# Gated expert values laid out as high, rest, high; the first norm before the bias factors; one block's routing closer together; block 2's sums later

## The chip, the core and the metric

The kernel runs on one core of one Trainium2 chip. Time is device time in microseconds from start to end of one execution. TensorE (PE) multiplies, VectorE (DVE), ScalarE (ACT) and GpSimd (POOL) compute, SyncE (SP) only issues transfers here. The queues run on their own and meet at semaphores.

## The reference, cut to what matters

The input is 16 sequences of 256 tokens with 128 values. Two mixture-of-experts stages stand around a first attention; a dense stage, a windowed attention and another dense stage follow.

```python
def _L0_ffn_ref(hidden_states, router_w, expert_bias, w_gate, w_down, w_gate_shared, w_down_shared):
    ...
    logits = x @ router_w.T + expert_bias[None, :]
    probs = jax.nn.sigmoid(logits)
    top_w, top_idx = jax.lax.top_k(probs, TOP_K)
    top_w = top_w / (jnp.sum(top_w, axis=-1, keepdims=True) + 1e-09)
    top_w = top_w * ROUTED_SCALE
    combine = combine.at[jnp.arange(T)[:, None], top_idx].set(top_w)
    h1 = jax.nn.silu(jnp.einsum('th,eih->eti', x, w_gate))
    h1w = h1 * combine.T[:, :, None]
    routed = jnp.einsum('eti,ehi->th', h1w, w_down)
    shared = jax.nn.silu(x @ w_gate_shared.T) @ w_down_shared.T
    return (routed + shared).reshape(B, S, H)
...
    x = x + 0.5 * _L0_ffn_ref(_layernorm(x, axis=-1), ...)
    x = x + _L0_attn_ref(_layernorm(x, axis=-1), ...)
    x = x + 0.5 * _L0_ffn_ref(_layernorm(x, axis=-1), ...)
    x = x + 0.5 * _L1_ffn_ref(_layernorm(x, axis=-1), ...)
    x = x + _L1_attn_ref(_layernorm(x, axis=-1), ...)
    x = x + 0.5 * _L1_ffn_ref(_layernorm(x, axis=-1), ...)
```

Each token goes to the 8 best of 160 experts. The first attention has 16 heads of 8 and subtracts alpha times the distance from its scores, the second looks at windows of 32 keys. `alpha` is softplus of a decay per head; its factors are the "bias factors" of the title.

## The kernel before

All 4096 tokens stay in SBUF as 8 blocks of 4 tiles of 128 tokens (`xs_all`). The stages, with the stretches of the trace in which they lie:

1. **Set-up, routing and scatter, 0 to 405 us.** For each block `route(0, b)` normalises (VectorE's chain of small steps, `norm`, L1210 to L1225), multiplies with the router, takes the 8 best experts of each token, computes each token's row in a buffer in HBM sorted by expert (`idx_all`, L1307), and then the weights (`weight`, 32 instructions of L1314). `scatter` on POOL issues 32 indirect DMAs per block (L526), which write the normalised rows to `xg`. The expert weights come in 12 chunks between the blocks (`weights`): SP loads (L452) into one of three stages, ScalarE casts to half precision (L979), VectorE subtracts and keeps the rest (L1196).
2. **Experts, 405 to 669 us, and again 1477 to 1738 us.** Rows are handled in 416 tiles of 128 rows, each of one expert, in 104 groups of 4. For group i, TensorE forms the gate product (L654, L656), VectorE adds its halves (L1361), ScalarE takes a tanh (L1030), VectorE forms the gated value `hu` (L1371). ScalarE writes its half-precision value twice, side by side (`hh`, L1037), VectorE writes the rest twice (`hl`, L1379). TensorE turns both (L668), ScalarE and VectorE copy the turned tiles (L1045, L1388), TensorE multiplies with the down weights (L681), ScalarE copies the result (L1052) and SP stores it. The down weights have the high part in partitions 0 to 63 and the rest in 64 to 127, so each product of a turned tile forms both. In one pass of its loop TensorE does the gate product of group i, turns group i-3 and multiplies group i-5; between them its queue loads the tiles' expert numbers into registers (L640). POOL gathers rows back (L540) and VectorE sums a token's 8 rows (`combine`, L1413 to L1422), one tile at a time.
3. **First attention with the second routing, 669 to 1477 us,** 128 pairs of (batch, head) units: `maximum` on VectorE (L1458), scores on TensorE, the exponential on ScalarE, and `divide` (L1469, L1472) on VectorE. Block s is routed (`route(1, s)`) after its attention. At the end POOL scatters blocks 6 and 7.
4. **Second attention with the dense stages, 1738 us to the end.**

The order of the work on every engine is one list, made when the kernel is built: `at(stage, *when)` gives each slot of a stage a position, counted in pairs of the attention, and `Order.run` sorts them (a slot that finds both shared PSUM banks taken is moved later). Every engine walks the same list and does its own part of each slot, in order. In `route`, slots 0 to 4 are the norm and the transposes, 5 and 7 the logits, 9 and 10 the selection, 12 and 14 the ranks up to the indices, 16 and 17 the weights, 18 what closes the block. Block s starts at w = 16 s.

The set-up: POOL writes zeros and constants (9 counts of `setup_pool`), then the products with `alpha` (L505, L509, L511: counts 10 to 12). VectorE computes the decay factors, two memsets (6 counts of `setup_dve`) and the cast of the third table of constants `conb` (L1186, count 7), which lies in the first weight stage until then. TensorE and VectorE wait for all 12 and 7 before anything else. SP waits for the same counts before its first weight load.

```python
                if c >= NSTAGE:
                    sp.wait_ge(w_done, c - NSTAGE + 1)
                else:
                    sp.wait_ge(setup_dve, 7)
                    sp.wait_ge(setup_pool, 12)
```

## Time and profile before

| | us |
|---|---|
| median of 3 runs | 2476.57 |
| lowest, highest | 2475.33, 2489.15 |
| the profiled execution | 2477.13 |
| its span in the trace | 2475.3 |

| stretch, us | PE busy | DVE busy | ACT busy | POOL busy | granted PE clock |
|---|---|---|---|---|---|
| 405 to 669 (experts) | 193.5 | 214.2 | 211.9 | 47.3 | 0.96 |
| 669 to 1391 (first attention) | 597.3 | 484.8 | 344.7 | 390.8 | 0.88 |
| 1391 to 1477 (last scatters) | 12.3 | 43.5 | 5.5 | 62.1 | 0.50 |
| 1477 to 1738 (experts) | 193.8 | 215.7 | 211.0 | 48.4 | 0.96 |
| 1738 to 1806 (start of the second attention) | 34.8 | 32.3 | 19.0 | 48.4 | 0.60 |
| 1806 to 2475 | 550.8 | 361.3 | 380.6 | 156.7 | 0.89 |

A stretch's busy times say which engine has room, not what sets its length: an instruction can wait for another queue, and a queue can spend time on register loads that count as idle. VectorE's instructions overlap a little, so the next one starts before the time of the one before it has run out. Times in timelines count from the start of the span. "Idle before, releaser" is inferred from semaphores; where the engine named was long done, it was something else.

### The profile page before, as it was taken

The numbers are of one execution on the slowest core, as the hardware profiler recorded it, in microseconds if no ns is written. First come the engines' busy times: TensorE is split into PE (matmuls) and PEld (weight loads), VectorE is DVE, ScalarE is ACT, GpSimd is POOL, SyncE is SP. The second block draws the span as 40 slices with busy tenths as digits, with TensorE's granted clock in tenths as the row PEclk, the third lists the DMA queues.
The fourth block names the chain that finished last, engine by engine and source line by source line (L and its number), as shares of the span: only waits on it lengthen the run. The fifth ranks groups of instructions, "written<-read, shape, count | busy, mean of one in ns | idle before, by whom it ended". The sixth has DMA issues, their size and how long they took to land.

```text
span 2475.3 us, 48403 instructions
## 1 busy us (share of the span) xinstructions
PE 1658.4 (67%) x16306; PEld 1059.8 (43%) x16306; DVE 1634.1 (66%) x5099; ACT 1237.1 (50%) x2223; POOL 1044.5 (42%) x1041
## 2 busy tenths in 40 slices
PE   1212213777689887887897517777568788888886
PEld 1111112555435444444444315555345555555554
DVE  5787883778745768668567748788464564655443
ACT  1211113887745544444553208888346656565654
POOL 4777773014256466766255460052662523320000
PEclk7555556999979898899898759999678988899998
DMA  9624215999711111111011039999210101100000
GB/s 377 243 104 144 90 47 115 220 213 241 183 38 44 35 44 42 50 47 43 18 35 34 28 73 217 218 239 214 80 43 20 36 23 30 31 19 5 6 6 10
DMA packets 381005, 229.47 MB, mean 93 GB/s; under 512 B 240736, under 2 KB 355552, under 8 KB 379104
## 3 DMA queue, kind: packets, MB, share of 16 engines
q1 hardware_dynamic: 348000, 159.19, 27.1%
q0 software_dynamic: 32768, 67.17, 9.2%
q8 instruction: 142, 2.33, 0.4%
q14 instruction: 95, 0.78, 0.1%
HBM read 54.29 MB, written 117.44 MB: 69 GB/s over the span
## 4 chain that ended last, share of the span: by engine, by line
PE 37%; DVE 27%; POOL 13%; issue 13%; ACT 8%; DMA 1%; DVEq 1%; SPq 0%; ACTq 0%; POOLq 0%
POOL xg L526 12%; PE bank L681 4%; DVE nmax L1458 3%; PE bank L712 3%; PE two_k L802 3%; DVE rarea L1314 3%; PE bank L841 3%; PE two_q L770 3%; PE bank L931 2%; PE two_k L654 2%; PE bank L919 2%; DVE arena L1388 2%; PE two_q L778 2%; PE two_k L814 2%; ACT arena L1045 2%
## 5 line engine op out<-in xcount | busy, mean ns | idle before, releaser
L540 POOL DMA_INDIRECT yk<-yg,idx_all x512 | 498.3, 973 | 805.9 <-DVE xs_all L1422 366.0
L526 POOL DMA_INDIRECT xg<-rarea,idx_all x512 | 530.0, 1035 | 325.6 <-DVE idx_all L1307 172.3
L1458 DVE TENSOR_REDUCE nmax<-two_q 128x4 f32<-128x1024 f32 (+1 forms) x256 | 261.8, 1023 | 251.5 <-PE two_q L778 248.9
L1118 ACT ACTIVATE arena<-two_k 128x1024 f32<-128x1024 f32 (+1 forms) x256 | 221.1, 864 | 251.8 <-PE two_k L820 246.3
L1361 DVE TENSOR_REDUCE arena<-two_k 128x256 f32<-128x512 f32 x208 | 143.8, 691 | 157.3 <-PE two_k L656 154.8
L572 PE MATMUL bank<-con,xn 128*128 128x128 f32 x128 | 29.0, 368 | 248.2 <-ACT xn L991 242.1
L654 PE MATMUL two_k<-wg,arena 128*128 x832 | 125.4, 233 | 76.1 <-DMA arena<-xg 75.1
L681 PE MATMUL bank<-wd,arena 128*128 x1664 | 137.2, 225 | 51.9 <-DVE arena L1388 31.0
L1314 DVE SCALAR_TENSOR_TENSOR rarea<-rarea,s 128x160 bf16<-128x160 f32 x512 | 166.7, 382 | 3.8
L1030 ACT ACTIVATE arena<-arena 128x256 f32<-128x256 f32 x208 | 86.9, 418 | 143.7 <-DVE arena L1361 133.5
L991 ACT ACTIVATE xn<-xs_all,ln 128x128 f32<-128x128 f32 x128 | 52.5, 482 | 209.2 <-DVE ln L1225 205.5
L802 PE MATMUL two_k<-con,alphaI 128*128 128x256 f16 x1024 | 150.3, 296 | 4.8 <-ACT arena L1118 4.8
L1037 ACT CAST arena<-arena 128x512 f16<-128x512 f32 x208 | 128.7, 619 | 45.6 <-DVE arena L1371 44.2
L1110 ACT ACTIVATE arena<-bank,con 128x128 f16<-128x128 f32 x256 | 80.2, 364 | 142.0 <-PE bank L789 141.1
L712 PE MATMUL bank<-xT,parx 128*128 128x512 f32 x224 | 144.4, 731 | 8.1 <-DVE rarea L1524 4.6
L1379 DVE TENSOR_TENSOR arena<-arena 128x512 f16<-128x512 f32 x208 | 142.4, 685 | 0.0
L681 PEld LDWEIGHTS bank<-wd,arena 128*128 128x128 f16 x1664 | 97.6, 99 | 89.4 <-issue 85.3
L770 PE MATMUL two_q<-con,alphaI 128*128 128x256 f16 x512 | 85.8, 295 | 66.9 <-DVE nmax L1458 66.9
L814 PE MATMUL two_k<-arena,con 32*128 32x256 f16 (+2 forms) x1280 | 128.7, 246 | 0.0
L802 PEld LDWEIGHTS two_k<-con,alphaI 128*128 128x128 f16 x1024 | 106.6, 107 | 51.4 <-issue 32.9
L668 PE MATMUL two_q<-con,arena 128*128 128x128 f16 x832 | 82.1, 222 | 69.3 <-ACT arena L1045 54.9
L654 PEld LDWEIGHTS two_k<-wg,arena 128*128 128x128 f16 x832 | 82.4, 99 | 105.1 <-issue 83.5
(171 smaller groups left out, 3960.0 us busy)
## 6 DMA issues: line engine op xcount, KB each, us to landing
yg<-arena SPq DMA_DIRECT2D x208, 256.0 KB
xg<-yk SPq DMA_DIRECT2D x52, 512.0 KB, 11.8
arena<-wdown SPq DMA_DIRECT2D x8, 1280.0 KB, 6.0
xg<-rarea,idx_all POOLq DMA_INDIRECT x512, 2.2
yk<-yg,idx_all POOLq DMA_INDIRECT x512
arena<-wgate SPq DMA_DIRECT2D x4, 1280.0 KB, 14.4
arena<-xg SPq DMA_TRANSPOSE x208
xs_all<-x SPq DMA_DIRECT2D x8, 256.0 KB, 8.8
```

The lines of the kernel that those rows point to most:

```text
L526: nc.gpsimd.indirect_dma_start(xg, bass.IndirectOffsetOnAxis(idx_all[:, b, c:c + 1], 0), xrow[:, b % 2, t, :], None).then_inc(scattered[b ...
L540: nc.gpsimd.indirect_dma_start(yk[:, n % YBUF, k, :], None, yg[0:needed(s) * XG * P, :], bass.IndirectOffsetOnAxis(idx_all[:, s, c:c + 1], ...
L654: nc.tensor.matmul(e_g[g % 2][:, t * P:(t + 1) * P], xh, w[:, bass.ds(e, P)], start=(t == 0), stop=False, skip_group_check=True)
L681: mm = nc.tensor.matmul(e_y[g % 2][:, t * D:(t + 1) * D], hT[:, g % 2, h, t * P:(t + 1) * P], w[:, bass.ds(e, P)], start=(t == 0 and h == ...
L712: nc.tensor.matmul(b_f[k][:, :], wq[:, n * P:(n + 1) * P], mid, start=True, stop=False, skip_group_check=True).then_inc(fill_full[k], 1)
L770: nc.tensor.matmul(b_q[j][:, qt * 256:qt * 256 + keys], lhs, rhs, start=(qt == 0), stop=False, skip_group_check=True)
L802: nc.tensor.matmul(b_k[j][:, kt * SEQ:(kt + 1) * SEQ], alphaI[:, half, h, :], c16("nd")[:, (1 - kt) * P:(3 - kt) * P], start=(kt == 0 and ...
L814: nc.tensor.matmul(b_k[j][:, c:c + nq], c16("ones", rows), nmaxT2[rows, K % 2, q0:q0 + nq], start=False, stop=False, skip_group_check=True)
L1118: nc.scalar.activation(pbuf[:, i:i + 2, 0:COLS[a]], two_k[:, :, 0:COLS[a]], ACT.Exp).then_inc(exp_done, 1)
L1314: ins = nc.vector.scalar_tensor_tensor(out=dump[:, k, :], in0=slot_[:, t, :], scalar=s8[:, t, k:k + 1], in1=probs[:, t, :], op0=ALU.is_equ ...
L1361: nc.vector.tensor_reduce(hs[:, g % 2, :, :], halves.rearrange("p t h n -> p t n h"), AX.X, ALU.add).then_inc(hs_ready, 1)
L1458: nc.vector.tensor_reduce(nmax[:, k % 2, c:c + 64].rearrange("p (j c) -> p j c", j=2)[:, :, 0:QT], two_q[:, :, :].rearrange("p j (t k) -> ...
```

## The change

Four edits:

- **Gated values.** `hh` and `hl` become one buffer `hhl` with three parts of 64 columns per tile: high, rest, high. ScalarE writes parts 0 and 2 in one instruction, VectorE writes part 1 only, half of what it wrote. TensorE turns parts 0 and 1 as one tile and parts 1 and 2 as the other, so that the second has the rest on top and the high value below; the sum of the four products is the same. TensorE now waits for both engines before the first turn, and ScalarE for the second turn before it writes again.
- **First norm.** VectorE and TensorE wait for counts 6 and 9 in place of 7 and 12. The cast of `conb` moves into VectorE's part of the first weight chunk, which comes after block 0's routing. TensorE waits for 12 and 7 when it enters the first attention. SP's waits are unchanged.
- **Block 6's second routing** gets positions closer together (0.5 in place of 0.82 between slots) and a little earlier, and its scatter's four slots lie at w + 34 and 0.9 apart.
- **Block 2's sums** in the second attention move from -8, -3, 0 and 3.5 to -2, 0.5, 2.8 and 5.

```diff
--- before.py
+++ after.py
@@ -140,11 +140,12 @@
             timed += at(("proj", a, s), *((3, 4.2, 4.9, 5.3, 5.7, 0.55) if s == 1 else
                                           (w - 15.2, w - 14, w - 13.2, w - 12.7, w - 12.2, 0.6)))
             timed += at(("out", a, s), w + 21.6, 0.5)
-            timed += at(("route", 1, s), w + 24, w + 25.3, w + 26.2, 0.82)
-            timed += at(("scatter", 1, s), w + 40.5, 3.5)
+            timed += at(("route", 1, s), *((w + 23.8, w + 25, w + 25.8, 0.5) if s == BLOCKS - 2 else
+                                           (w + 24, w + 25.3, w + 26.2, 0.82)))
+            timed += at(("scatter", 1, s), *((w + 34, 0.9) if s == BLOCKS - 2 else (w + 40.5, 3.5)))
         else:
             if s >= 2:
-                timed += at(("combine", a, s), *((-8, -3, 0, 3.5) if s == 2 else (w - 42.6, 3)))
+                timed += at(("combine", a, s), *((-2, 0.5, 2.8, 2.2) if s == 2 else (w - 42.6, 3)))
             timed += at(("ffn", 0, s), *((0.2, 1.2, 1.9, 0.33) if s == 1 else (7.2, 8.3, 9, 0.4) if s == 2 else
                                          (w - 32.4, w - 31.2, w - 30.45, 0.5)))
             timed += at(("proj", a, s), *((8.2, 9.2, 9.7, 10.1, 10.5, 0.38) if s == 1 else
@@ -313,8 +314,8 @@
         hs = carve(arena, 36864, 2 * XG * INTER).rearrange("p (i t n) -> p i t n", i=2, t=XG)
         th = carve(arena, 12288, 2 * XG * INTER).rearrange("p (i t n) -> p i t n", i=2, t=XG)
         hu = carve(arena, 14336, 2 * XG * INTER).rearrange("p (i t n) -> p i t n", i=2, t=XG)
-        hh = carve(arena, 16384, 2 * XG * P, F16).rearrange("p (i t c n) -> p i t c n", i=2, t=XG, c=2)
-        hl = carve(arena, 18432, 2 * XG * P, F16).rearrange("p (i t c n) -> p i t c n", i=2, t=XG, c=2)
+
+        hhl = carve(arena, 16384, 2 * XG * 3 * INTER, F16).rearrange("p (i t c n) -> p i t c n", i=2, t=XG, c=3)
         hT = carve(arena, 20480, 2 * 2 * XG * P, F16).rearrange("p (i h n) -> p i h n", i=2, h=2)
         ye = carve(arena, 24576, YST * XG * D).rearrange("p (i n) -> p i n", i=YST)
 
@@ -560,8 +561,8 @@
         def _(pe):
             pe.wait_ge(consts_in, 48)
             pe.wait_ge(params_in, 16)
-            pe.wait_ge(setup_pool, 12)
-            pe.wait_ge(setup_dve, 7)
+            pe.wait_ge(setup_pool, 9)
+            pe.wait_ge(setup_dve, 6)
 
             def turn(stage):
                 k, n = use(*stage, "xT")
@@ -659,14 +660,14 @@
 
                 def turn_h(i):
                     g = l * XGROUPS + i
-                    for dst, src, made, copied, done in ((e_hh, hh, hh_ready, hTh_ready, hh_turned),
-                                                         (e_hl, hl, hl_ready, hTl_ready, hl_turned)):
-                        pe.wait_ge(made, g + 1)
+                    pe.wait_ge(hh_ready, g + 1)
+                    pe.wait_ge(hl_ready, g + 1)
+                    for dst, c, copied, done in ((e_hh, 0, hTh_ready, hh_turned), (e_hl, 1, hTl_ready, hl_turned)):
                         if g >= 2:
                             pe.wait_ge(copied, g - 1)
                         for t in range(XG):
                             mm = nc.tensor.transpose(dst[g % 2][:, :].bitcast(F16)[:, t * P:(t + 1) * P],
-                                                     src[:, g % 2, t, :, :].rearrange("p c n -> p (c n)"), c16("ident"))
+                                                     hhl[:, g % 2, t, c:c + 2, :].rearrange("p c n -> p (c n)"), c16("ident"))
                         mm.then_inc(done, 1)
 
                 def down(i, experts_in):
@@ -749,6 +750,9 @@
                 mm.then_inc(fill_full[k], 1)
 
             def attention(a):
+                if a == 0:
+                    pe.wait_ge(setup_pool, 12)
+                    pe.wait_ge(setup_dve, 7)
                 def unit(u):
                     s, n = u // UNITS, u % UNITS
                     b, h = n // HEADS, n % HEADS
@@ -1033,8 +1037,8 @@
                     g = l * XGROUPS + i
                     act.wait_ge(hu_ready, g + 1)
                     if g >= 2:
-                        act.wait_ge(hh_turned, g - 1)
-                    nc.scalar.copy(hh[:, g % 2, :, :, :], hu[:, g % 2, :, :].unsqueeze(2)
+                        act.wait_ge(hl_turned, g - 1)
+                    nc.scalar.copy(hhl[:, g % 2, :, 0:3:2, :], hu[:, g % 2, :, :].unsqueeze(2)
                                    .broadcast_to([P, XG, 2, INTER])).then_inc(hh_ready, 1)
 
                 def copy_high(i):
@@ -1183,12 +1187,15 @@
                                            op0=ALU.max, op1=ALU.add).then_inc(setup_dve, 1)
             for n in range(2):
                 nc.vector.memset(b_o[:, :] if n == 0 else full0, 0.0).then_inc(setup_dve, 1)
-            nc.vector.tensor_copy(conb[:], stage[0][:, 0:CONSTSB["_all"][1]]).then_inc(setup_dve, 1)
-            dve.wait_ge(setup_dve, 7)
-            dve.wait_ge(setup_pool, 12)
+            dve.wait_ge(setup_dve, 6)
+            dve.wait_ge(setup_pool, 9)
 
             def weights(c):
                 yield 0
+                if c == 0:
+                    dve.wait_ge(consts_in, 48)
+                    nc.vector.tensor_copy(conb[:], stage[0][:, 0:CONSTSB["_all"][1]]).then_inc(setup_dve, 1)
+                    dve.wait_ge(setup_dve, 7)
                 dve.wait_ge(w_hi, c + 1)
                 src = stage[c % NSTAGE]
                 if c < GATE_CHUNKS:
@@ -1376,8 +1383,7 @@
                     dve.wait_ge(hh_ready, g + 1)
                     if g >= 2:
                         dve.wait_ge(hl_turned, g - 1)
-                    nc.vector.tensor_tensor(hl[:, g % 2, :, :, :], hu[:, g % 2, :, :].unsqueeze(2)
-                                            .broadcast_to([P, XG, 2, INTER]), hh[:, g % 2, :, :, :],
+                    nc.vector.tensor_tensor(hhl[:, g % 2, :, 1, :], hu[:, g % 2, :, :], hhl[:, g % 2, :, 0, :],
                                             ALU.subtract).then_inc(hl_ready, 1)
 
                 def copy_low(i):
```

## Rows read from the trace of the kernel before

**Rows 1.** The page, part 1: busy us of each engine, share of the span, instructions.

```profile
PE 1658.4 (67%) x16306; PEld 1059.8 (43%) x16306; DVE 1634.1 (66%) x5099; ACT 1237.1 (50%) x2223; POOL 1044.5 (42%) x1041
```

**Rows 2.** Line L526, first phase (ns min/median/max, first and last start); POOL timeline.

```profile
L526 POOL DMA_INDIRECT xg<-rarea,idx_all x256: 957/962/3182, 48.2 to 401.6; - x128
...
92.62 1.04 POOL L526 DMA_INDIRECT xg<-rarea,idx_all  x1 [0.30 <-issue]
```

**Rows 3.** Timeline (start us, us, engine line), the set-up and the first norm.

```profile
10.91 3.60 POOL L505 TENSOR_TENSOR arena<-con,alpha 128x2048 f32<-128x2048 f32 x1 [5.74 <-DVE alpha L1182]
11.55 3.30 DVE L1186 CAST conb<-arena 128x608 bf16<-128x608 f32 x1
14.58 2.02 POOL L509 CAST alphaI<-arena 128x2048 f16<-128x2048 f32 x1
16.68 4.05 POOL L511 TENSOR_TENSOR alphaI<-arena,alphaI 128x2048 f16<-128x2048 f32 x1
20.82 0.87 DVE L1210 BATCH_NORM_STATS2 stats<-xs_all 128x6 f32<-128x128 f32 x4 [5.97 <-issue]
22.66 0.16 DVE L1221 TENSOR_TENSOR ln<-ln 128x4 f32<-128x4 f32 x1
```

**Rows 4.** Timeline of SP, ACT and DVE, from routing block 0 to block 1's indices.

```profile
46.01 1.05 SPq L452 DMA_DIRECT2D arena<-wgate  x1
55.47 2.33 ACT L979 CAST wg<-arena 128x2560 f16<-128x2560 f32 x1 [21.55 <-DMA arena<-wgate]
61.07 2.82 DVE L1196 TENSOR_TENSOR wg<-arena,wg 128x2560 f16<-128x2560 f32 x1
88.76 0.18 DVE L1307 TENSOR_SCALAR idx_all<-s 128x32 int32<-128x32 f32 x1
```

**Rows 5.** Line L452, window 145 to 420 us: time from a weight load's issue to landing.

```profile
DMA to landing us min/median/max: 5.8/6.0/7.2
```

**Rows 6.** Instruction groups, 470 to 660 us, by form (busy us, mean ns).

```profile
L1379 DVE TENSOR_TENSOR arena<-arena 128x512 f16<-128x512 f32 x76 | 52.1, 685 | 0.0
L1371 DVE SCALAR_TENSOR_TENSOR arena<-arena 128x256 f32<-128x256 f32 x76 | 31.6, 416 | 0.0
```

**Rows 7.** Timeline of one group of expert tiles; the register loads, 480 to 560 us.

```profile
525.18 0.69 DVE L1379 TENSOR_TENSOR arena<-arena 128x512 f16<-128x512 f32 x1
526.50 0.69 DVE L1361 TENSOR_REDUCE arena<-two_k 128x256 f32<-128x512 f32 x1 [0.63 <-PE two_k L656]
527.01 0.38 PE L668 MATMUL two_q<-con,arena 128*128 128x128 f16 x4 [0.55 <-ACT arena L1045]
...
L640 PEldq TENSOR_LOAD <-etab x65: 327/357/821, 479.4 to 559.6; - x65
```

**Rows 8.** Timeline of DVE, PE and POOL at the end of the first attention.

```profile
1361.54 1.23 DVE L1458 TENSOR_REDUCE nmax<-two_q 128x4 f32<-128x1024 f32 x1 [0.92 <-PE two_q L778]
1388.93 0.18 DVE L1307 TENSOR_SCALAR idx_all<-s 128x32 int32<-128x32 f32 x1
1390.00 0.38 DVE L1314 SCALAR_TENSOR_TENSOR rarea<-rarea,s 128x160 bf16<-128x160 f32 x1
1391.42 2.05 PE L886 MATMUL bank<-parx,arena 128*128 128x128 f32 x8 [0.77 <-ACT arena L1142]
1400.80 0.69 DVE L1489 TENSOR_TENSOR xs_all<-bank,xs_all 128x512 f32<-128x512 f32 x1
1404.20 0.87 DVE L1210 BATCH_NORM_STATS2 stats<-xs_all 128x6 f32<-128x128 f32 x4
...
1431.14 0.96 POOL L526 DMA_INDIRECT xg<-rarea,idx_all  x1 [0.41 <-DVE idx_all L1307]
```

**Rows 9.** Timeline of DVE and PE, the first pairs of the second attention.

```profile
1797.52 0.28 DVE L1413 TENSOR_SCALAR ysum<-yk,w_all 128x128 f32<-128x128 f32 x1 [1.68 <-DMA yk<-yg,idx_all]
1803.68 0.82 DVE L1458 TENSOR_REDUCE nmax<-two_q 128x4 f32<-128x640 f32 x1
...
1805.50 1.12 PE L572 MATMUL bank<-con,xn 128*128 128x128 f32 x4 [8.51 <-ACT xn L991]
```

## The prediction

> **What bounds the kernel now.** I read the page first. TensorE is busy for 67% of the span and VectorE for 66%, GpSimd for 42% [rows 1]: no engine is the limit of the whole, so each edit has to be priced in its own stage. I then read POOL's timeline and the groups of instructions stage by stage, and last the timelines of the few places that the edits touch.
>
> In the first phase (routing of eight blocks, scatter of their rows) POOL issues 256 indirect DMAs from 48.2 us to 401.6 us, one behind another with 0.30 us between them; block 1's first is at 92.62 [rows 2], so a block takes 44.4 us and the phase ends 354 us after POOL's first scatter. What moves this phase is the moment at which a block's indices are ready, and only if POOL has to wait for it. Block 1's are written at 88.76 to 88.94 [rows 4]: 3.7 us before POOL wants them.
>
> In the expert phases (two, of 104 groups of four tiles) the view to read is one group's timeline. The reader should see that VectorE idles 0.63 us before its reduction, for TensorE's gate product; that the differences are written from 525.18 to 525.87, and TensorE starts to turn that group's values only at 527.01 [rows 7], 1.1 us later. The same row names ScalarE's copy as releaser, but that copy's turn was long past: between the products TensorE's queue loads tile numbers into registers, 65 loads of 327 to 821 ns in 80 us [rows 7]. So TensorE's own queue paces the group, not VectorE.
>
> At the end of the first attention VectorE makes block 6's 32 weights from 1390.00 to 1400.80, and only then takes block 7's attention output (L1489) and starts block 7's norm at 1404.20; its indices release POOL at 1431.14 after a wait of only 0.41 us, that is, block 6's scatter ended there too [rows 8]. At the start of the second attention VectorE waits 1.68 us for a gather, sums one tile, normalises block 1 and comes to the second pair's maximum at 1803.68; TensorE has then waited 8.51 us at 1805.50 [rows 9].
>
> **The change part by part.** The sum is made against the profiled execution: its span of 2475.3 us plus the 1.8 us around it is 2477.1 us, 0.5 us above the median of the runs shown (2476.57).
>
> *Gated values as high, rest, high.* VectorE's L1379 writes 256 columns in place of 512: 685 ns becomes about the 416 ns of L1371, which is as wide [rows 6]. That is 0.27 us in each of 208 groups, 56 us of VectorE's time. ScalarE still writes 512 columns, TensorE still turns 8 tiles and multiplies 8. The cover for my price of nothing is the 0.63 us for which VectorE idles per group. The new wait is in TensorE's queue: the turn of the high values now waits for the rest as well, with the down product and the next gate product queued behind it. The rest is there 1.1 us before the turn begins [rows 7], so it costs nothing in the steady stretch; where a tile of sums sits in VectorE's order, TensorE waits for the rest today already, and the shorter L1379 (0.27 us earlier) and the turn of the high values that no longer overlaps that wait (four transposes, at most the 0.38 us of their row [rows 7], less because they overlap the next four) cancel. I take -0.5 us for both phases. Ends: -56 if VectorE paced the loop, +79 if every group waited for its four transposes (208 times 0.38 us).
>
> *First norm not held by the bias factors.* The cast L1186 leaves the front and the norm no longer waits for POOL's L505, L509 and L511, which end at 20.73. It can start at about 11.7, where the cast started, in place of 20.82 [rows 3]: 9.1 us earlier, if POOL does not disturb it. But it then runs beside those three. The one VectorE instruction that the trace shows beside a POOL computation, the cast, took 3.30 us for 608 columns and ended 0.34 us after L505 did [rows 3]: it was held until POOL was through. This is the nearest row, and I take it for the norm's arithmetic from its first scalar step on (two such steps stand ahead of L1221, so about 13.1 with a start at 11.7), but not for the statistics. The first step then waits until 14.51 (L505's end), the next until L509 ends, L1221 until L511 ends, about 20.9, against 22.66 before: the norm gains G = 1.8 us. If only steps with one input are held, L1221 runs at 16.9 and G = 5.8; if none is, G = 9.1; if the statistics are held too, G is about 0.
> The Trainium skill (SBUF — State Buffer, Who interferes with whom) states that VectorE and GpSimd share a pair of ports as an exclusive lock, and that a VectorE instruction with two inputs in SBUF contends with a GpSimd instruction that reads SBUF. The cast's row agrees with a lock; no row of before shows a two-input instruction against it. By the rule G is 1.8; by the row alone it may be up to 5.8.
>
> The cast is not gone, it is moved into the first weight chunk, behind the whole of block 0's routing, and SP's first weight load waits for it (the count 7). This is what is late next. Before, that load was issued at 46.01, ScalarE cast it from 55.47 and VectorE subtracted at 61.07 without waiting [rows 4]. Now VectorE comes to it at about 61.0 - G, where its subtraction stood before, and there follow, in line: the cast and its semaphore 0.5; SP's issue 0.1; landing 6.0, the median of loads in a quiet queue [rows 5]; ScalarE's cast 2.33 [rows 4] and 0.1; so the subtraction starts 9.1 us later than it would have, and block 1's norm, routing and indices stand behind it in VectorE's queue. Block 1's indices come at 88.94 + 9.1 - G = 98.0 - G, and POOL starts on them 0.3 us later [rows 2] at 98.3 - G, in place of 92.62. With G = 1.8 that is 96.5: +3.9 us. With G = 5.8 it is 0, with 9.1 it is -3.4, with 0 it is +5.7. From there POOL is back to back again, so the whole phase ends later by as much. The loads for block 2's zeros queue behind the same wait on SP; they are wanted 40 us later and cost nothing.
>
> *Block 6's routing closer together.* In VectorE's order the last steps of routing 6 move from positions 132 to 135 of the attention's pairs to 128 to 130, its logits and selection from 124.7-130 to 123.3-127, and its 32 scatter DMAs from 136.5-147 to 130-133. Nothing is removed. The 10.8 us of weights [rows 8] now lie before the last divisions and not between block 7's output and its use; three pairs' maxima and the last three divisions come behind VectorE work instead. Laying the instructions in the new order behind pair 125's maximum at 1361.54 [rows 8] with their old durations, VectorE is busy almost without a gap up to the last division near 1394.5 (an estimate), and the output product's chain follows it uncovered: before, it ran from the last division, right behind block 6's indices at 1389.1, to L886's end at 1393.5 [rows 8], 4.4 us without VectorE's own steps, call it 5. L1489 starts near 1399.6. Of the 3.4 us between L1489 and the norm, twice 0.69 us are L1489 and its sister; the other 2 us, owner and weight steps, are already done. Block 7's norm starts about 3 us earlier than 1404.20. Block 6's indices are ready some 9 us earlier, so POOL is free in time. I take -3. Ends: -7, the most if L1489 met no weights, and +3, if the maxima held up make TensorE's pairs wait.
>
> *Block 2's sums later.* The first two tiles of sums move from positions -8 and -3 to -2 and 0.5, the last two from 0 and 3.5 to 2.8 and 5. The first is still summed when its gather lands, since nothing stands between. The second now lies between block 1's norm and the second maximum, long gathered. So VectorE no longer waits 1.68 us there, and the norm stands before the tile: the second maximum comes 1.7 us earlier and the norm 4 us (the wait and the tile, which is some 2.4 of the 6.2 us from L1413 to the maximum) [rows 9]; TensorE's third pair, which needs the norm's transposes and the maximum, comes 2 to 3 us earlier. One more tile of 2.4 us lies inside the attention, and POOL's later gathers, which wait for freed buffers, start some us later; VectorE's idle time, of which the 34% left beside its busy time [rows 1] is the mean, covers most of it. I take -2; ends -4 and +4.
>
> **Sum.** 2477.1 + 3.9 - 3 - 2 - 0.5 = 2475.5 us.
>
> **Rivals.**
> *The port leaves small instructions alone.* The cast has 608 columns, the norm's steps have 4; if they slip through, G is 5.8 to 9.1, the first phase comes out at 0 to -3.4, and the time at 2468 to 2472. For it: the cast is far the longer instruction, and what held it may need its length. Against it: no row shows a small step getting past a POOL computation.
> *VectorE paces the experts.* Then 0.27 us a group shows: up to -56, 2420 us; with a tenth to a third of the groups, 2458 to 2470. Against: the 0.63 us of idle time [rows 7].
> *The turn waits (slower).* If TensorE reaches the turn before the rest is written, each group pays 0.38 us: 79 us over 208, 2556 us. It decides from the point at which the rest comes over 1.1 us later relative to the turn; only the groups behind a tile of sums are near it.
> *The moved work lands on the attentions (slower).* Held maxima at the tail (+3) and late gathers at the second start (+4) in place of the gains, beside +3.9: 2477.1 + 3.9 + 7 = 2488 us.
> *Nothing of it reaches the end.* Phase and tail cancel within the noise; that is the forecast's own neighbourhood.
>
> **How the numbers follow.** Forecast with its neighbours (2471 to 2481) 0.52; small instructions free 0.17; part of the groups gain 0.10; all groups gain 0.05; the turn waits 0.03; moved work on the attentions 0.13. The likeliest is 2475.5. The range 2461 to 2488 leaves out most of the last-named expert cases. A measurement of this kernel can tell about 1% (25 us) from no change: faster than 2452 only if most groups gain, 0.06; slower than 2501 only if the turn waits in most, 0.04; within it 0.90.
>
> **What would show it.** In the changed kernel's trace: L1379's successor at about 416 ns with VectorE idling 0.9 us before each reduction and the same 2.5 us between groups; the first norm's scalar steps starting right behind the ends of L505, L509 and L511; VectorE idle some 9 us before the first subtraction of weights, and POOL idle 5 to 6 us before block 1's scatter; L1489 near 1399.6 shifted by the phase before it; the gather wait of 1.68 us gone. I am wrong if groups come closer together than before, if POOL never waits between blocks 0 and 1, or if block 7's norm starts later relative to the last attention pair.

## Result and the profile after

The changed kernel takes 2457.14 us (median of 4 runs, 2456.47 to 2459.81) against 2479.06 us of the kernel before (4 runs beside them, 2475.33 to 2489.15): a ratio of 0.9913, 95% interval 0.9895 to 0.9931. That is 0.9% faster; the forecast was 2475.5 us with a range of 2461 to 2488, so the time lies 4 us below the range. The profiled execution has a span of 2458.0 us (before 2475.3). Line numbers shift by 1 to 8 in the changed file: L668 is now L669, L1379 is L1386, L526 is L527, L1458 is L1464, L1489 is L1495. Single executions far out (6098 us of run 3, 2583 and 5549 us of the kernel before) are left out of the medians and ratios below.

Engines, from the page (columns as in [rows 1]). VectorE lost 52 us of busy time, but the span lost 17:

```profile
PE 1676.1 (68%) x16306; PEld 1072.2 (44%) x16306; DVE 1581.8 (64%) x5099; ACT 1219.5 (50%) x2223; POOL 1040.8 (42%) x1041
```

Where the time went, by milestones read from the two timelines (us from the span's start; the last column is the change of each stretch, and rounding can move it by 0.1):

| milestone | before | after | stretch |
|---|---|---|---|
| last scatter DMA of the first phase starts | 401.6 | 406.9 | +5.3 |
| first gate product of expert phase 1 | 407.5 | 412.8 | 0 |
| last copy of its results starts | 668.6 | 656.3 | -17.6 |
| first maximum of attention 1 | 703.5 | 691.2 | 0 |
| its last maximum | 1368.4 | 1366.9 | +10.7 |
| last scatter DMA behind it | 1471.1 | 1466.8 | -2.7 |
| first gate product of expert phase 2 | 1476.7 | 1472.6 | +0.1 |
| last copy of its results starts | 1736.1 | 1716.1 | -15.9 |
| first maximum of attention 2 | 1795.0 | 1774.2 | -0.9 |
| its last maximum | 2428.8 | 2410.7 | +2.8 |
| end of the span | 2475.3 | 2458.0 | +0.8 |

So the whole gain, 33.5 us, lies in the two expert phases, where I had priced 0.5, and the other stretches give 16 us of it back (not all by the other edits: see the section on the clock). The expert phases in the view by windows (window, length, then busy us of TensorE, its weight loads, VectorE, ScalarE, GpSimd; granted clock, DMA share, GB/s), before and after:

```profile
407.50:668.60 261.10, 193.53 (x2496) 146.93 (x2496) 213.88 (x463) 211.46 (x416) 47.29 (x48) 0.97 1.06 219
1476.70:1736.10 259.40, 193.96 (x2496) 147.42 (x2496) 214.13 (x463) 210.43 (x415) 48.36 (x48) 0.96 1.07 220
```

```profile
412.80:656.30 243.50, 194.53 (x2496) 150.19 (x2496) 186.13 (x462) 201.98 (x415) 46.98 (x48) 0.95 1.16 234
1472.60:1716.10 243.50, 193.98 (x2496) 148.14 (x2496) 187.61 (x463) 202.13 (x416) 46.79 (x48) 0.96 1.15 235
```

TensorE's work is the same and its clock within 0.02; a group takes 2.34 us (243.5 / 104) in place of 2.51.

The set-up of the changed kernel (timeline; compare [rows 3]). The norm starts at 11.77, and three of its steps last until a GpSimd computation ends (at 14.62, 16.60 and 20.73): 13.20 + 1.45 = 14.65, 14.88 + 1.73 = 16.61, 16.84 + 3.91 = 20.75. Undisturbed, such a step takes 0.16 or 0.17 us. The first of the three has one input, the other two have two:

```profile
11.02 3.60 POOL L506 TENSOR_TENSOR arena<-con,alpha 128x2048 f32<-128x2048 f32 x1 [5.85 <-DVE alpha L1186]
13.20 1.45 DVE L1225 TENSOR_SCALAR ln<-mv 128x4 f32<-128x4 f32 x1
14.68 1.92 POOL L510 CAST alphaI<-arena 128x2048 f16<-128x2048 f32 x1
14.88 1.73 DVE L1228 TENSOR_TENSOR ln<-ln 128x4 f32<-128x4 f32 x1
16.68 4.05 POOL L512 TENSOR_TENSOR alphaI<-arena,alphaI 128x2048 f16<-128x2048 f32 x1
16.84 3.91 DVE L1230 SCALAR_TENSOR_TENSOR ln<-ln 128x4 f32<-128x4 f32 x1
20.79 0.16 DVE L1228 TENSOR_TENSOR ln<-ln 128x4 f32<-128x4 f32 x1
```

And what the moved cast did to the first weights (compare [rows 4] and [rows 2]):

```profile
58.59 0.48 DVE L1197 CAST conb<-arena 128x608 bf16<-128x608 f32 x1
59.09 0.34 SPq L453 DMA_DIRECT2D arena<-wgate  x1
66.05 2.32 ACT L983 CAST wg<-arena 128x2560 f16<-128x2560 f32 x1 [34.61 <-DMA arena<-wgate]
68.48 2.83 DVE L1203 TENSOR_TENSOR wg<-arena,wg 128x2560 f16<-128x2560 f32 x1 [9.42 <-ACT wg L983]
...
96.90 0.96 POOL L527 DMA_INDIRECT xg<-rarea,idx_all  x1 [8.35 <-DVE idx_all L1314]
```

GpSimd idles 8.35 us between the scatters of blocks 0 and 1 where it waited for nothing before.

### The profile page after: what moved, and what is told of

Its sections match the earlier page's. It is cut to its first block, busy times and chain, and to the rows that moved or that the text cites. A ratio compares the mean times of both kernels' runs of the same rounds, so it can differ in the third digit from the quotient of the medians.

```text
span 2458.0 us, 48201 instructions
## 1 busy us (share of the span) xinstructions
PE 1676.1 (68%) x16306; PEld 1072.2 (44%) x16306; DVE 1581.8 (64%) x5099; ACT 1219.5 (50%) x2223; POOL 1040.8 (42%) x1041
## 4 chain that ended last, share of the span: by engine, by line
PE 39%; DVE 25%; POOL 13%; issue 11%; ACT 8%; DMA 3%; SPq 1%; DVEq 0%; ACTq 0%; POOLq 0%
POOL xg L527 13%; PE bank L713 4%; DVE nmax L1464 3%; PE two_k L806 3%; PE bank L682 3%; PE bank L845 3%; DVE rarea L1321 3%; PE two_q L774 3%; DMA yg<-arena 2%; PE bank L935 2%; PE bank L923 2%; PE two_q L782 2%; PE two_k L655 2%; PE two_k L818 2%; PE two_q L669 2%
## 5 line engine op out<-in xcount | busy, mean ns | idle before, releaser
L527 POOL DMA_INDIRECT xg<-rarea,idx_all x512 | 528.9, 1033 | 337.6 <-DVE idx_all L1314 182.8
L1464 DVE TENSOR_REDUCE nmax<-two_q 128x4 f32<-128x1024 f32 (+1 forms) x256 | 261.6, 1022 | 255.5 <-PE two_q L782 253.0
L1056 ACT COPY arena<-bank 128x512 f32<-128x512 f32 x208 | 122.7, 591 | 28.2 <-DMA yg<-arena 26.6
L669 PE MATMUL two_q<-con,arena 128*128 128x128 f16 x832 | 83.3, 224 | 77.8 <-ACT arena L1049 34.7
L818 PE MATMUL two_k<-arena,con 32*128 32x256 f16 (+2 forms) x1280 | 131.6, 250 | 0.0
L573 PEld LDWEIGHTS bank<-con,xn 128*128 128x128 f32 x128 | 19.3, 186 | 245.5 <-ACT xn L995 214.3
```

Source lines behind the costliest of these rows:

```text
L527: nc.gpsimd.indirect_dma_start(xg, bass.IndirectOffsetOnAxis(idx_all[:, b, c:c + 1], 0), xrow[:, b % 2, t, :], None).then_inc(scattered[b ...
L818: nc.tensor.matmul(b_k[j][:, c:c + nq], c16("ones", rows), nmaxT2[rows, K % 2, q0:q0 + nq], start=False, stop=False, skip_group_check=True)
L1464: nc.vector.tensor_reduce(nmax[:, k % 2, c:c + 64].rearrange("p (j c) -> p j c", j=2)[:, :, 0:QT], two_q[:, :, :].rearrange("p j (t k) -> ...
```

## Why the expert phases became faster

Two explanations fit the result. **Theory Q**: TensorE's own queue paces the group, as the prediction read it, and the edit shortened that queue: the kernel before has two wait instructions there per group for its transposes, one ahead of each four, the changed kernel has one, ahead of all eight (in the whole group three in place of four). **Theory V**: VectorE's shorter instruction did it.

Views of single lines, 480 to 560 us (some 32 groups before, some 35 after; ns min/median/max, first and last start). The wait instructions and the register loads of tile numbers, before (L666) and after (L667, L641; the loads of before are in [rows 7]):

```profile
L666 PEldq EVENT_SEMAPHORE  x64: 51/51/51, 482.0 to 559.5; - x64
```

```profile
L667 PEldq EVENT_SEMAPHORE  x35: 51/51/51, 480.9 to 557.7; - x35
L641 PEldq TENSOR_LOAD <-etab x71: 327/332/787, 480.5 to 559.7; - x71
```

Two waits a group became one. The median load of 357 ns in this window is no mark of the kernel before: over the whole run it is 333 ns there and 332 ns in the changed kernel. The Trainium skill (Perfetto Trace Analysis, Identifying Dependency Chains) says that an instruction which waits for several engines may get event-semaphore instructions ahead of it with the additional waits; the traces agree: before, each set of transposes waited for two semaphores, and each had such an instruction (64 in 32 groups).

In the timeline of one group the effect can be read: from the first weights of the transposes to the first weights of the down product 0.76 us before (526.98 to 527.74), 0.63 us after (527.78 to 528.41).

```profile
526.98 0.24 PEld L668 LDWEIGHTS two_q<-con,arena 128*128 128x128 f16 x4 [0.67 <-issue]
...
527.74 0.26 PEld L681 LDWEIGHTS bank<-wd,arena 128*128 128x128 f16 x3 [0.29 <-issue]
```

```profile
527.78 0.24 PEld L669 LDWEIGHTS two_q<-con,arena 128*128 128x128 f16 x4 [0.38 <-ACT arena L1041]
...
528.41 0.11 PEld L682 LDWEIGHTS bank<-wd,arena 128*128 128x128 f16 x2 [0.17 <-issue]
```

The register load (about 0.33 us) stands in the queue between the transposes and the down product. The trace has it start while the transposes still run, and the wait in their middle puts it off: in the median group of 440 to 640 us the load starts 0.18 us behind the first weights of the transposes in the kernel before and 0.05 us behind them in the changed one, while from its end to the first weights of the down product it is 0.25 us in both. What the wait costs by itself is settled by the runs. Before each, what was expected of it, as recorded.

**Run 1: only the merged wait.** The kernel before, with

```diff
-                    for dst, src, made, copied, done in (... hh_ready ..., ... hl_ready ...):
-                        pe.wait_ge(made, g + 1)
+                    pe.wait_ge(hh_ready, g + 1)
+                    pe.wait_ge(hl_ready, g + 1)
+                    for dst, src, copied, done in (...):
```

> The kernel before with one edit: TensorE waits for both halves of the gated values ahead of the eight transposes, in place of once ahead of each four; VectorE still writes 512 columns. Theory Q (TensorE's queue paces the group, and the wait of its own between the two sets of transposes delayed the register load behind them by about 0.2 us a group): the expert phases shorten like those of the changed kernel, by 13 to 17 us each, and the time is 2445 to 2453 us (before 2479). Theory V (VectorE's shorter instruction made the gain): the expert phases stay at 261 and 259 us, and the time is 2479.

Measured: 2450.32 us, ratio to before 0.9883 (0.9859 to 0.9907). Windows of its two expert phases:

```profile
407.70:653.30 245.60, 194.50 (x2496) 148.75 (x2496) 215.81 (x466) 200.71 (x416) 49.22 (x48) 0.95 1.17 233
1465.30:1705.70 240.40, 193.43 (x2496) 149.16 (x2496) 214.28 (x466) 202.80 (x416) 48.73 (x48) 0.95 1.15 238
```

VectorE is as busy as before (215 us), and the phases are about as short as in the changed kernel: 15.5 and 19.0 us less than before. The register load starts 0.05 us behind the first weights of the transposes, as in the changed kernel. Theory Q holds. This kernel has none of the other edits, and its median is about 7 us below the changed one's (0.9883 against 0.9913 of before, with intervals that overlap).

**Run 2: the wait back in the middle.** The changed kernel, with one more wait, for a count that has been reached, ahead of the second four transposes:

```diff
+                        if c == 1:
+                            pe.wait_ge(hl_ready, g + 1)
                         if g >= 2:
                             pe.wait_ge(copied, g - 1)
```

> The changed kernel with one edit: a second, long satisfied wait for the rest stands again between the two sets of four transposes, so that it becomes an instruction of its own in TensorE's queue; VectorE still writes 256 columns. Theory Q: the expert phases go back to 257 to 262 us each and the time to 2485 to 2492 us (changed kernel 2457). Theory V: they stay at 243.5 each, time 2457. If both parts matter half: some 2473.

Measured: 2486.3 us, ratio to before 1.0025 (1.0004 to 1.0046). The phases are back at the length of before with VectorE at the low busy time of after:

```profile
412.70:672.00 259.30, 192.16 (x2496) 146.67 (x2496) 186.99 (x466) 211.48 (x416) 46.40 (x48) 0.97 1.08 221
1483.30:1742.40 259.10, 192.89 (x2496) 147.52 (x2496) 187.04 (x466) 210.44 (x416) 46.36 (x48) 0.96 1.06 221
```

The load is put off to 0.18 us again. A wait that waits for nothing costs (259.3 - 243.5) / 104 = 0.15 us a group here, 31 us in all; the later start of the load, 0.12 us, is most of it.

**Run 3: VectorE wide again.** The changed kernel, with the rest written twice (high, rest, high, rest):

```diff
-                    nc.vector.tensor_tensor(hhl[:, g % 2, :, 1, :], hu[:, g % 2, :, :], hhl[:, g % 2, :, 0, :],
+                    nc.vector.tensor_tensor(hhl[:, g % 2, :, 1:4:2, :], hu[...].broadcast_to([P, XG, 2, INTER]), hhl[:, g % 2, :, 0:3:2, :],
```

> The changed kernel with VectorE writing 512 columns again (the rest twice, as high, rest, high, rest), TensorE's merged waits kept. Theory Q: the instruction takes 685 ns again, the expert phases stay at 243.5 us each, within 3, time 2457 to 2462. Theory V: each of 208 groups pays up to 0.27 us, the phases go back to 257 to 262, time 2485 to 2492.

Measured: 2454.11 us, ratio 0.9911 (0.989 to 0.9932), as the changed kernel; the instruction took 686 ns (417 in the changed kernel) and the phases 247.2 and 244.8 us, the first 0.7 us outside the 3 us that I allowed:

```profile
L1386 DVE TENSOR_TENSOR arena<-arena x36: 684/686/693, 479.9 to 559.9; 128x512 f16<-128x512 f32 x36
```

The three runs settle it: the merged wait made the gain; the shorter VectorE instruction, which the edit seems to be about, made none that these runs can tell. In the seven profiles with the expert loop of the changed kernel a phase takes 238 to 245 us; the two with the merged wait and the wide instruction (runs 1 and 3) give 240 to 247.

## What bounds the groups now

**Run 5: one register load a group.** If the queue paces the groups, a load less should show. The changed kernel, keeping the tile numbers from the gate product for the down product:

```diff
-                    if i >= 5:
-                        to_down = experts_of(i - 5)
...
-                        down(i - 5, to_down)
+                        down(i - 5, held.pop(i - 5))
```

> The changed kernel with the tile numbers of a group loaded into TensorE's registers once, for its gate product, and kept there for its down product five groups later, in place of a second load between gate product and transposes. Theory Q (the loads in TensorE's queue pace the group): the idle time of about 0.39 us between the last gate product's weights and the transposes goes from each group, up to 81 us of 208 groups; with VectorE (1.8 us busy in a group of 2.3) and the queues' hand-overs next, I expect 215 to 230 us a phase in place of 243.5 and 2400 to 2435 us. Rival D (the DMA engines, whose share of busy time is 9 tenths or more in these phases, are what now bounds a group): the phases stay within 3 us of 243.5, time 2452 to 2460.

Measured: 2455.6 us, ratio 0.9902 (0.9883 to 0.992); phases of 239.2 and 243.3 us, inside the 238 to 245 of the loop with two loads. The load is gone from the queue (36 in place of 71), and the time is not. The granted clock was a little lower, 0.91 and 0.92 in place of 0.95 and 0.96. In the waits, 413 to 652 us (total, times, longest), ScalarE's copy of the results now waits for the store of earlier ones, and TensorE's down product for that copy:

```profile
ACT arena L1054 <- DMA yg<-arena: 32.3, 33, 2.4
PE bank L682 <- ACT arena L1054: 22.7, 22, 2.4
```

The same wait is absent in the kernel before and 13.6 us in the changed one, over the same window:

```profile
ACT arena L1056 <- DMA yg<-arena: 13.6, 22, 1.7
```

**Runs 11 and 12: half the store.** In the second expert phase only two of a group's four tiles of results are stored, once in the kernel with one load and once in the kernel before (the other half of this output is left out). The first phase, with whole stores, is the comparison within the same execution:

```diff
+                        kept = XG // 2 if l == 1 else XG
-                        sp.dma_start(yg_store[i - XAHEAD], ye[...])
+                        sp.dma_start(yg_store[i - XAHEAD][:, 0:kept, :], ye[...][:, 0:kept, :])
```

> The kernel with one register load a group, in whose second expert phase only two of the four tiles of each group's result are stored (half of the bytes of that DMA; this part of the output is left out). Rival D of the run with one load (the DMA engines bound a group there): the second phase falls from 243 to 205 to 225 us while the first stays at 239 to 243. If the DMAs are not the limit: both stay at 239 to 243.

> The kernel before, in whose second expert phase only two of the four tiles of each group's result are stored (this part of the output is left out). Theory Q (TensorE's queue paced the groups of the kernel before, the DMAs were no limit there): the second phase stays at 255 to 260 us. If the DMAs already took part of it: 240 to 250.

Second phases of the one (upper) and of the other:

```profile
1477.60:1704.60 227.00, 189.11 (x2496) 149.49 (x2496) 189.52 (x465) 193.03 (x416) 46.27 (x48) 0.96 1.02 193
```

```profile
1472.40:1725.20 252.80, 195.52 (x2496) 150.41 (x2496) 214.21 (x465) 207.94 (x416) 50.30 (x48) 0.95 0.88 174
```

With one load the phase falls from 243.3 to 227.0, short of the 205 to 225 expected, while the first phase takes 244.8; in the kernel before it falls from 259.4 to 252.8, between the two bands I had written, and the first phase takes 257.6. So the queue had most of it before and the transfers a small part. How they had it is not shown: ScalarE hardly waited for stores in that kernel (0.4 us in 1475 to 1705 us). Once the wait is merged, the stores take part in holding the loop: 231 to 240 GB/s is what these phases reached with whole stores. Half the bytes did not free it: in the second phase of run 11 ScalarE still waits 21.8 us for stores, and why the phase still takes 227 us (193 GB/s) stays open.

## The first norm and the late weights

**Run 6: this edit undone** in the changed kernel (cast in the front, all of GpSimd's factors waited for).

> The changed kernel with the edit of the first norm alone undone: the cast stands in the front again, the norm waits for all of GpSimd's bias factors. Theory (the late first weight load costs more than the early norm gains): first scatter at 48.2 in place of 45.7, but the last one of the first phase at 401.6 in place of 406.9; time 5.3 us below the changed kernel, 2452. Rival (the 5 us do not reach the end): 2457.

Measured: 2448.59 us, ratio 0.9874 (0.9852 to 0.9897). First scatter at 48.1, last at 401.1. The edit costs 5.8 us at that milestone (401.1 to 406.9); the medians stand 8.5 us apart, the ratios 0.0039 (some 10 us) with intervals that just overlap, so the milestone is the better measure. Both are more than the 5.3 us expected.

**Run 4: the cast in the shadow of the first norm.** VectorE idles behind the norm until the logits come; the cast goes there:

```diff
                 yield from norm(stage)
+                if l == 0 and b == 0:
+                    nc.vector.tensor_copy(conb[:], ...).then_inc(setup_dve, 1)
+                    dve.wait_ge(setup_dve, 7)
```

> The changed kernel with the cast of the bfloat16 constants done by VectorE right behind the first norm's last step, where VectorE waits for ScalarE and TensorE anyway, in place of behind the whole of block 0's routing. Theory (late first weight load): the load is issued near 43.5 us again, block 1's indices come at about 87, POOL never waits between blocks 0 and 1, the last scatter starts at 399 in place of 406.9, and the time is 7.8 us below the changed kernel: 2449. Rival (what POOL waits for is something else in block 1's routing, or the 8 us are taken back by the table and the first expert loads): POOL still idles before block 1's scatter, or the last scatter comes early and the time stays within 2 us of 2457.

Measured: 2447.91 us, ratio 0.9878 (0.9855 to 0.99). First scatter at 45.8, last at 399.7. The weights are loaded and subtracted in time:

```profile
45.94 1.06 SPq L453 DMA_DIRECT2D arena<-wgate  x1
...
58.71 2.82 DVE L1200 TENSOR_TENSOR wg<-arena,wg 128x2560 f16<-128x2560 f32 x1
...
88.30 0.96 POOL L527 DMA_INDIRECT xg<-rarea,idx_all  x1 [0.30 <-issue]
```

So the late load was the cause: it costs 7.2 us at the last scatter (399.7 to 406.9), the early norm by itself is worth 1.9 (401.6 to 399.7), and the edit as made nets the +5.3. It was half a good one.

## Block 6's routing and its scatter

The pairs 120 to 127 of the first attention, from maximum to maximum, take 31.7 us in place of 25.5. Windows before and after; VectorE's busy time in them rises from 11.2 to 19.3 us, and the instructions from 17 to 48:

```profile
1343.00:1368.40 25.40, 23.80 (x222) 13.41 (x223) 11.24 (x17) 11.58 (x21) 14.08 (x15) 0.87 0.12 42
```

```profile
1335.20:1366.90 31.70, 28.90 (x271) 16.07 (x271) 19.28 (x48) 16.39 (x27) 6.40 (x7) 0.90 0.05 17
```

Behind them 2.7 us come back. The timeline of the changed kernel shows where the rest stayed (compare [rows 8]):

```profile
1342.46 0.96 POOL L527 DMA_INDIRECT xg<-rarea,idx_all  x1 [0.30 <-issue]
1373.50 0.96 POOL L527 DMA_INDIRECT xg<-rarea,idx_all  x1 [30.08 <-DVE idx_all L1314]
...
1394.07 0.87 DVE L1217 BATCH_NORM_STATS2 stats<-xs_all 128x6 f32<-128x128 f32 x4
...
1422.05 0.18 DVE L1314 TENSOR_SCALAR idx_all<-s 128x32 int32<-128x32 f32 x1
```

Block 7's norm starts 27.2 us behind the last maximum, in place of 35.8, but that maximum itself comes 6.2 us later in its block. Counted from the maximum of pair 120, which the edit does not move, the norm starts at 58.9 us in place of 61.2, so 2.3 us are gained, near the 3 that I gave it. The last scatter starts at 131.6 in place of 128.1 by the same count, 3.5 us later: the loss lies in GpSimd's queue. GpSimd stood 30 us for block 6's indices with 24 of block 5's 32 DMAs done: the new positions (130 and 130.9 for block 6's first two tiles) lie ahead of block 5's last tile (131). Those eight DMAs move behind the last maximum, and GpSimd comes to block 7 at 1427.3, 5 us after its indices are there.

**Run 7: the edit undone** in the changed kernel.

> The changed kernel with block 6's routing and scatter in the first attention back at their old places. Theory: the pairs 120 to 127 take 6.2 us less, the way from the last maximum to the last scatter 2.8 us more (102.7 in place of 99.9), time 3.4 us below the changed kernel: 2453 to 2454. Rival (the prediction's: the edit gains about 3 us at the tail and costs nothing ahead of it): 2460.

Measured: 2450.35 us, ratio 0.9884 (0.9863 to 0.9905). Pairs 120 to 127 take 25.5 us, and from the last maximum to the last scatter it is 103.0: both milestones as expected, so the edit costs 6.2 - 3.1 = 3.1 us. The time fell by more than expected: the medians are 6.8 us apart.

**Run 9: block 5's scatter wholly ahead of block 6's.** The changed kernel, with

```diff
-            timed += at(("scatter", 1, s), *((w + 34, 0.9) if s == BLOCKS - 2 else (w + 40.5, 3.5)))
+            timed += at(("scatter", 1, s), *((w + 35.5, 0.5) if s == BLOCKS - 2 else (w + 40.5, 3.5)))
```

> The changed kernel with the start of block 6's scatter moved so that all four tiles of block 5's scatter stand ahead of it in GpSimd's order (in the changed kernel block 5's last tile stands behind two of block 6's). Theory (GpSimd idled 30.1 us for block 6's indices with block 5's last eight DMAs in its queue, and those eight end up behind the last maximum): the idle time before block 6's first DMA falls to about 20 us, block 7's scatter is released by its indices again and not by the end of block 6's, and the last scatter starts 94 to 96 us behind the last maximum in place of 99.9; time 5 us below the changed kernel, 2452. Rival (block 7's indices themselves come later, or GpSimd's order does not matter): 99.9 and 2457.

Measured: 94.1 us from the last maximum to the last scatter, as expected, and block 7's scatter is released by its indices, after a wait, at the second of these rows:

```profile
1374.82 0.96 POOL L527 DMA_INDIRECT xg<-rarea,idx_all  x1 [19.92 <-DVE idx_all L1314]
1422.40 0.96 POOL L527 DMA_INDIRECT xg<-rarea,idx_all  x1 [6.18 <-DVE idx_all L1314]
```

From the maximum of pair 120 the last scatter comes at 125.7 us, 5.9 us earlier than in the changed kernel and 2.4 us earlier than before. The total is less clear. The median, 2454.99 us, is 2 us below the changed kernel's, but the kernel before, run beside it, was slower than in the first comparison (2484 us for 2479), and by the ratios (0.9878, 0.9848 to 0.9908, for 0.9913) it is 9 us, with intervals that overlap. In the one profile the first attention takes 4.4 us more up to pair 120, where no edit touches it (648.4 us for 644.0); TensorE is busy for 547.1 us there in place of 543.0 with the same 4502 products.

**Run 10: both mended**, the cast early and the scatter in order.

> The changed kernel with two places mended: the cast right behind the first norm, and block 5's scatter wholly ahead of block 6's. If both gains add: last scatter of the first phase near 400, 95 us from the last maximum of the first attention to the last scatter, 2443 us. If one of them is given back: 2448 to 2452.

Measured: 2443.91 us, ratio to before 0.9832 (0.9802 to 0.9862), the fastest of all: 13 us below the changed kernel by the medians, 20 by the ratios. Both milestones are there (399.9; 94.1 us).

## Block 2's sums, and what the clock does to the attentions

**Run 8: the sums back at their old places** in the changed kernel.

> The changed kernel with block 2's sums in the second attention back at their old places. Theory (the gain of some 2 us at pairs 2 to 16 is used up by pair 48): the eighth pair comes 2 to 4 us later after the first, pairs from the 48th on stay where they are, time within 2 us of 2457. Rival (the prediction's): 2 us slower at the end, 2459.

Measured: 2459.01 us, ratio 0.9912 (0.989 to 0.9933). The single executions lie between 2448.5 and 2465.2 us, so the time cannot tell the two expectations apart. The start of the second attention in the changed kernel (compare [rows 9]): no wait for a gather any more, the second maximum 6.9 us behind the first in place of 8.7, TensorE's wait 4.27 us in place of 8.51:

```profile
1774.24 0.83 DVE L1464 TENSOR_REDUCE nmax<-two_q 128x4 f32<-128x640 f32 x1 [0.62 <-PE two_q L782]
1778.67 0.28 DVE L1419 TENSOR_SCALAR ysum<-yk,w_all 128x128 f32<-128x128 f32 x1
1781.14 0.82 DVE L1464 TENSOR_REDUCE nmax<-two_q 128x4 f32<-128x640 f32 x1
...
1780.48 1.11 PE L573 MATMUL bank<-con,xn 128*128 128x128 f32 x4 [4.27 <-ACT xn L995]
```

Pair 8 (the first is pair 0) comes 41.9 us behind the first in the changed kernel, 45.1 in run 8, and 45.6 in the kernel before. This gain is clear of the scatter: it is 41.9 to 43.8 us in the ten profiles with the new order, 44.2 to 45.6 in the four with the old one. From there on it is lost in something else: from the first to the last maximum the new order takes 634.1 to 646.9 us, the old one 633.8 to 644.1. Pairs 32 to 40 of the second attention in the kernel before (upper) and in run 1, which has the same order of work there:

```profile
1978.90:2025.30 46.40, 37.91 (x369) 24.46 (x369) 24.96 (x80) 25.27 (x47) 7.57 (x8) 0.83 0.07 18
```

```profile
1946.90:1996.30 49.40, 40.95 (x369) 26.54 (x369) 24.99 (x81) 25.29 (x47) 7.55 (x8) 0.77 0.06 17
```

The same instructions, VectorE and ScalarE as busy, and 3 us more at a granted clock of 0.77 in place of 0.83. It is so in the first attention too, where no edit touches the pairs 64 to 72: 57.0 us at 0.89 before, 58.8 at 0.81 after:

```profile
1031.80:1088.80 57.00, 40.93 (x337) 22.45 (x337) 50.38 (x198) 22.39 (x39) 38.79 (x39) 0.89 0.16 46
```

```profile
1022.50:1081.30 58.80, 45.29 (x337) 24.02 (x336) 50.35 (x198) 22.37 (x38) 38.73 (x39) 0.81 0.15 44
```

Up to pair 120 the first attention took 639.5 to 648.4 us in the fourteen profiles of this study, with one order of work; the second took 633.8 to 646.9. The changed kernel (upper) and run 3, which has its order of work there, up to pair 120:

```profile
691.20:1335.20 644.00, 543.00 (x4502) 295.23 (x4502) 446.74 (x1504) 310.16 (x511) 351.30 (x362) 0.89 0.13 38
```

```profile
694.20:1333.90 639.70, 535.48 (x4502) 292.82 (x4502) 447.30 (x1505) 309.55 (x511) 352.20 (x362) 0.90 0.13 38
```

The other engines are as busy, and the stretch is longer where TensorE's 4502 products take longer. In every profile the granted clock has only its two levels, 1.2 and 2.4 GHz, and the pairs at which it is low differ from profile to profile; what decides at which pairs is not shown here. So 4.5 us of the 10.7 by which the first attention grew are the clock, 6.2 are the edit of the routing, and an edit worth less than some 5 us can be read only from its own milestones, not from the total.

## The prediction, point by point

- **What paces an expert group: right.** TensorE's queue, not VectorE (runs 1 to 3). The rival with VectorE as the bound gave times near the measured one, for a reason that run 3 excludes.
- **The price of the gated values: wrong, and with it the forecast.** -0.5 us against -33.5. The step that failed is "The new wait is in TensorE's queue": I weighed the merged wait only as something that TensorE might wait for, and gave no price to the wait instruction that the edit takes away. The kernel before had two wait instructions a group at its transposes, the changed one has one; the one in the middle put off the register load, and in a loop that its queue paces this is on the path: 33.5 us over 208 groups, 0.16 us each. The sign that I had named for being wrong, groups closer together than before, came (2.34 us for 2.51). My own reading of [rows 7] should have led to it. That the rest is ready in time, 1.1 us ahead, was right, and so the +79 did not come. I expected VectorE to idle 0.9 us before its reduction; in the group at 525 to 528 us of the changed kernel it idled 0.42 and 0.47 us, and over 440 to 640 us its mean such wait is 0.61 us for 0.54 before. The group itself became 0.17 us shorter, which takes most of the 0.27 us back.
- **The first norm: mechanism right, size near.** The norm's steps are held until GpSimd's computations end, one after another, with G = 2.5 us (first scatter at 45.7 in place of 48.2) for my 1.8, and two-input steps of 0.16 us took 1.73 and 3.91 us beside GpSimd. By the rule of the Trainium skill (SBUF — State Buffer, Who interferes with whom) they contend with a GpSimd instruction that reads SBUF, and these rows agree. The weights: the subtraction at 68.48, 9.9 us behind the cast, where I had 9.1 from the point at which it would have stood; the load landed and was seen by ScalarE 6.96 us after its issue, for my 6.0. Block 1's scatter starts 4.3 us later than before (96.90 for 92.62), behind 8.35 us of idle time where I had 5 to 6, and the phase ends 5.3 us later, for my 3.9.
- **The routing of block 6: wrong sign.** -3 forecast, +3.5 found in the profile (6.2 less 2.7), +3.1 by run 7. VectorE's part was laid out nearly right: block 7's norm starts 2.3 us earlier, counted from pair 120's maximum, for my 3. The 6.2 us by which the last pairs grew are inside this count, and the 10.8 us of weights that no longer stand behind them pay for it. The step that failed is "POOL is free in time": I did not lay out GpSimd's order with the new positions beside block 5's, and eight of block 5's DMAs ended up behind block 6's first. With them ahead, run 9 has the last scatter 5.8 us sooner behind the last maximum (94.1 for 99.9), and the edit is worth 2 to 3 us.
- **Block 2's sums:** the start came as worked out (second maximum 1.8 us earlier for my 1.7, the transposes 4.2 for my 4), the gain was 3 us or so at pair 8 (41.9 for 45.1 in run 8), and whether any of it reaches the end, where I had -2, these runs cannot tell.
- **The clock:** the sum had no term for it; it took 4.5 us in the first attention.
- **The range** left out most of the cases with a gain in the experts, and its lower end was 4 us above the result. The forecast missed by 18 us where the experts' term alone missed by 33, since the other misses went the other way; that it came no further off is luck. Run 2, the changed kernel without the experts' gain, takes 2486.3 us, 11 above the forecast and just inside the range.

## What to carry to other kernels

When an engine's queue paces a loop, its sequencer's instructions are the price list: count the waits that stand alone and the register loads in one turn of the loop, and price each that an edit adds or removes, even when what it waits for has long happened. A position in a hand-written order has to be checked against every stage that shares the queue, not only against the one that is moved. And a gain of a few microseconds ahead of a clock-limited stretch has to be proved at its own milestone.

## What was not expected of the hardware

- A wait for a count already reached, between two sets of four transposes, cost 0.15 us a group (run 2), three times the 51 ns that its own row shows: it put off the register load behind it by 0.12 us.
- Removing a register load of 332 ns from every group gained nothing that can be told (run 5), and halving the store in the same kernel gained 16 us in its phase (run 11).
- The same attention work took up to 9 us more or less, by where the granted clock fell in it.
